# Two transformer layers in one kernel: first layers of the MLPs and feature projections as three rounded passes, biases added where results leave PSUM, row norms between MLPs on VectorE

**Trace summary.** How to read it: one execution, slowest core, us unless ns; L and a number is a source line. 1 busy time by engine, 2 the same in 40 slices (tenths; PEclk the granted TensorE clock), 3 DMA queues, 4 the chain that set the end, 5 groups by cost and what they waited for, 6 DMA issues and landing times.

```text
span 609.5 us, 10278 instructions
## 1 busy us (share of the span) xinstructions
PE 563.0 (92%) x3612; PEld 384.6 (63%) x3612; DVE 329.0 (54%) x907; ACT 333.2 (55%) x845; POOL 373.7 (61%) x515
## 2 busy tenths in 40 slices
PE   2858999999999999999999999899999989999994
PEld 1524556566656666565666566575757577869874
DVE  4536665757775668666576754202012136656743
ACT  2415666676766676666766666446262635462340
POOL 4215757566987667895768884275358684646622
PEclk9998999999999999999999999999999999999998
DMA  8311232222111111111111110000000000000001
GB/s 202 87 53 52 88 122 91 92 75 70 53 53 54 44 61 43 62 36 70 35 52 53 53 53 1 1 1 1 1 1 1 0 1 2 1 1 19 19 0 35
DMA packets 19340, 26.53 MB, mean 44 GB/s; under 512 B 3220, under 2 KB 10004, under 8 KB 19032
## 3 DMA queue, kind: packets, MB, share of 16 engines
q1 hardware_dynamic: 19288, 25.86, 13.1%
HBM read 8.03 MB, written 1.05 MB: 15 GB/s over the span
## 4 chain that ended last, share of the span: by engine, by line
PE 59%; POOL 18%; DVE 7%; DMA 6%; issue 5%; ACT 3%; DVEq 1%; SPq 1%; POOLq 0%; ACTq 0%
PE banks L1192 10%; PE banks L1023 10%; PE banks L1030 9%; PE banks L1069 8%; DMA rope_s<-rope_b 5%; POOL probs L407 5%; PE banks L1214 3%; POOL yc L416 3%; POOL xns L416 3%; PE banks L1080 3%; POOL k_rot L399 3%; PE banks L1238 2%; DVE rope_b L578 2%; PE banks L1012 2%; POOL x_sb L429 1%
## 5 line engine op out<-in xcount | busy, mean ns | idle before, releaser
L819 ACT ACTIVATE probs<-banks,negmax 128x512 f32<-128x512 f32 (+3 forms) x256 | 132.2, 525 | 65.4 <-DVE negmax L584 62.7
L407 POOL TENSOR_SCALAR probs<-probs,recip 128x512 f32<-128x512 f32 (+3 forms) x256 | 132.9, 535 | 51.8 <-DVE recip L590 51.7
L584 DVE TENSOR_REDUCE negmax<-banks 128x2 f32<-128x1024 f32 (+3 forms) x128 | 102.3, 820 | 61.8 <-PE banks L1023 61.7
L1030 PEld LDWEIGHTS banks<-ident,probs 128*128 128x128 f32 x640 | 69.1, 141 | 68.4 <-issue 39.3
L1030 PE MATMUL banks<-ident,probs 128*128 128x128 f32 x640 | 97.6, 283 | 5.8 <-POOL probs L407 4.2
L1023 PE MATMUL banks<-k_rot,q_rot 64*128 64x256 f32 (+3 forms) x512 | 96.7, 476 | 2.9 <-POOL k_rot L399 2.9
L1069 PE MATMUL banks<-pt,lat_tok 128*64 128x256 f32 (+3 forms) x512 | 76.0, 439 | 0.0
L399 POOL TENSOR_TENSOR q_rot<-rope_a,rope_s 128x512 f32<-128x512 f32 x32 | 40.8, 1275 | 49.6 <-DMA rope_s<-rope_b 49.5
L375 POOL TENSOR_TENSOR rstd<-vareps,minus_half 128x4 f32<-128x4 f32 x28 | 28.9, 1033 | 55.8 <-DVE vareps L535 55.6
L830 ACT COPY pt<-banks 128x512 f32<-128x512 f32 x64 | 38.0, 594 | 38.5 <-PE banks L1030 38.5
L578 DVE TENSOR_TENSOR rope_b<-banks,rope 128x512 f32<-128x512 f32 x64 | 44.0, 687 | 17.1 <-PE banks L1001 14.0
(11 more groups left out here) (152 smaller groups left out, 915.3 us busy)
## 6 DMA issues: line engine op xcount, KB each, us to landing
rope_s<-rope_b SPq DMA_DIRECT2D x128, 128.0 KB, 2.0
w<-in_w SPq DMA_DIRECT2D x2, 768.0 KB
rope<-in_rope SPq DMA_DIRECT2D x4, 256.0 KB, 10.4
we<-in_we SPq DMA_DIRECT2D x2, 512.0 KB
out_x<-x_sb SPq DMA_DIRECT2D x4, 256.0 KB, 2.4
x_sb<-in_x SPq DMA_DIRECT2D x1, 768.0 KB, 6.4
wqk_raw<-in_wqk SPq DMA_DIRECT2D x2, 384.0 KB, 11.9
wvu<-in_wvu SPq DMA_DIRECT2D x1, 512.0 KB, 7.4
```

The source lines that it names most:

```text
L407: last = nc.gpsimd.tensor_scalar(cols, cols, recip[:, par, k, u:u + 1], 1.0, ALU.mult, ALU.mult)
L584: V.tensor_reduce(negmax[:, par, k], score_ps[k % 2][:, :, 0:n], AX.X, ALU.max, negate=True).then_inc(max_done, 1)
L819: last = A.activation(probs[par][:, u, query_tile_at(j):query_tile_at(j + 1)], score_ps[k % 2][:, u, 0:P * (j + 1)], ACT.Exp, bias=negmax[ ...
L1030: last = tr(ps[:, at + (j - kt) * P:at + (j - kt + 1) * P], probs[m.parity(ahead)][:, u, query_tile_at(j) + kt * P:query_tile_at(j) + (kt ...
```

**Old kernel.**

| | us |
|---|---|
| median of three (612.18 to 612.74) | 612.51 |
| profiled execution, its own time | 611.34 |
| its span | 609.5 |
| TensorE busy in the span (granted clock 0.994 of full) | 563.0 (92%) |
| GpSimd, ScalarE, VectorE busy in the span | 373.7, 333.2, 329.0 |
| 420 to 440 us (MLP 1, features 0): TensorE, GpSimd, ScalarE, VectorE busy | 19.0, 9.9, 8.9, 1.4 of 20 |
| 480 to 500 us (MLP 3): the same | 17.7, 16.7, 9.9, 4.0 of 20 |
| 520 to 540 us (experts): the same | 19.6, 11.3, 10.3, 12.3 of 20 |
| one VectorE tensor_tensor of 128x512 f32 reading PSUM | 0.68 to 0.69 |

**Computes.**

```python
x = x + LN(attention0(LN(x)))      # 16 causal heads with a latent K/V
x = x + LN(mlps(LN(x)))
x = x + LN(feature_attention(LN(x)))
x = x + LN(experts(LN(x)))         # top 2 of 16 experts, and a shared one

def mlps(x, gate_w, w1, b1, w2, b2, sw1, sb1, sw2, sb2):   # 2 routed, 1 shared, hidden 512
    top1 = argmax(softmax(xf @ gate_w.T), axis=-1)
    masked = xf[None] * one_hot(top1, 2).T[:, :, None]
    h = relu(einsum('end,edh->enh', masked, w1) + b1[:, None, :])
    routed = (einsum('enh,ehd->end', h, w2) + b2[:, None, :]).sum(axis=0)
    return routed + relu(xf @ sw1 + sb1) @ sw2 + sb2

def feature_attention(x, Wq, bq, Wk, bk, Wv, bv, Wo, bo):   # 16 heads of 8
    q, k = exp(-square(x @ Wq + bq) / 2), exp(-square(x @ Wk + bk) / 2)
    coeff = sum over each head of q * k
    return (coeff * (x @ Wv + bv)) @ Wo + bo
```

**Modification.** The 48 first-layer products of the MLPs and the 12 feature projections, one f32 product each before, become three fp32r passes; inputs and weights are split into a rounded high part and a low part (the rest). The high parts of the inputs are copied out of PSUM by ScalarE, the low parts come from VectorE, the second expert's parts are differences. The MLP weights are split inside the attention stage, over three of its steps. The eight products of ones with a bias row, which put the biases into PSUM, go; VectorE adds the biases (held in all partitions) where it moves results from PSUM to SBUF, which ScalarE did before. The masking of the inputs by expert, and the centring and scaling of four of the sets of rows between MLPs with their residual adds, go from GpSimd to VectorE; the power that gives 1/std stays on GpSimd.

```diff
-        b2 = sb("b2", [P, NT * D])
-        bo = sb("bo", [P, NT * D])
+        b2 = sb("b2", [P, NMLP, D])
+        bo = sb("bo", [P, D])
         spread_f = sb("spread_f", [P, EC, P])
-        ones = sb("ones", [P, P])
...
+        w1_hi = sb("w1_hi", [D, NMLP, HID], F32R)
+        w1_lo = sb("w1_lo", [D, NMLP, HID], F32R)
...
-        xT_e = [sb(f"xT_e{i}", [P, S], scope=late) for i in range(2)]
+        xs_hi = [sb(f"xs_hi{i}", [P, S], F32R, late) for i in range(NMLP)]
+        xs_lo = [sb(f"xs_lo{i}", [P, S], F32R, late) for i in range(NMLP)]
+        yv = sb("yv", [P, NT, D], scope=late)
+        b2_sum = sb("b2_sum", [P, D], scope=late)
+        b2_all = sb("b2_all", [P, NT, D], scope=late)
+        bo_all = sb("bo_all", [P, NT, D], scope=late)
+        wqkv_hi = sb("wqkv_hi", [D, 3, D], F32R, late)
+        wqkv_lo = sb("wqkv_lo", [D, 3, D], F32R, late)
...
-        xT_b = sb("xT_b", [P, S], scope=late)
+        xb_hi = sb("xb_hi", [P, S], F32R, late)
+        xb_lo = sb("xb_lo", [P, S], F32R, late)
...
+                src = t[name]
+                if name == "b2":
+                    src = src[:, 0:D].partition_broadcast(P)
+                elif name == "bo":
+                    src = src[0, 0:D].partition_broadcast(P)
+                sp.dma_start(dst[rows], src).then_inc(late_in, 16)
...
-            nc.gpsimd.memset(ones[:], 1.0).then_inc(late_set, 1)
             nc.gpsimd.memset(disp_t[:].bitcast(F32), 0.0).then_inc(late_set, 1)
-            nc.gpsimd.memset(b2[:], 0.0).then_inc(late_set, 1)
-            nc.gpsimd.memset(bo[:], 0.0).then_inc(late_set, 1)
             nc.gpsimd.memset(spread_f[:], 0.0).then_inc(late_set, 1)
...
+                if W1_AT <= m.at < W1_AT + NMLP:
+                    i = m.at - W1_AT
+                    pool.wait_ge(w1_hi_done, i + 1)
+                    nc.gpsimd.tensor_tensor(w1_lo[:, i], w1[:, i], w1_hi[:, i].bitcast(F32),
+                                            ALU.subtract).then_inc(w1_lo_done, 1)
...
             def weights_split():
-                pool.wait_ge(we_hi_done, 2)
+                pool.wait_ge(we_hi_done, 3)
+                nc.gpsimd.tensor_tensor(wqkv_lo[:], wqkvo[:, 0:3], wqkv_hi[:].bitcast(F32), ALU.subtract).then_inc(we_lo_done, 1)
                 nc.gpsimd.tensor_tensor(we1_lo[:], we1[:], we1_hi[:].bitcast(F32), ALU.subtract).then_inc(we_lo_done, 1)
                 nc.gpsimd.tensor_tensor(ws12_lo[:], ws12[:], ws12_hi[:].bitcast(F32), ALU.subtract).then_inc(we_lo_done, 1)
 
-            def by_expert(c):
-
-                pool.wait_ge(first_done, c + 1)
-                for i in range(NT):
-                    last = nc.gpsimd.tensor_scalar(xm[:, i], xns[:, NT * c + i], first[:, i:i + 1], 1.0, ALU.mult, ALU.mult)
-                last.then_inc(xm_done, 1)
-                pool.wait_ge(xT_e0, c + 1)
-                nc.gpsimd.tensor_tensor(xT_e[1][:], xT[:], xT_e[0][:], ALU.subtract).then_inc(xT_e1, 1)
+            def second_high(c):
+                pool.wait_ge(xa_hi, c + 1)
+                pool.wait_ge(e0_hi, c + 1)
+                if c:
+                    pool.wait_ge(hid_ps, NMLP * HC * c)
+                nc.gpsimd.tensor_tensor(xs_hi[2][:], xs_hi[0][:].bitcast(F32), xs_hi[1][:].bitcast(F32),
+                                        ALU.subtract).then_inc(e1_hi, 1)
 
             def residual(n, c, done):
                 power(n)
@@ -488,14 +507,14 @@
                 pool.wait_ge(qk_done, c + 1)
                 nc.gpsimd.tensor_tensor(qkprod[:], qk[:, 0], qk[:, 1], ALU.mult).then_inc(prod_done, 1)
 
-            by_expert(0)
-            residual(ROWS_A[3], 3, x_added)
-            normed(ROWS_A[3] + 1, 3)
+            second_high(0)
+            power(ROWS_A[3])
+            power(ROWS_A[3] + 1)
             weights_split()
             for c in range(1, B):
-                by_expert(c)
-                residual(ROWS_B[c - 1], c - 1, x_added)
-                normed(ROWS_B[c - 1] + 1, c - 1)
+                power(ROWS_B[c - 1])
+                second_high(c)
+                power(ROWS_B[c - 1] + 1)
...
                 dve.wait_ge(gate_ps, c + 1)
-                V.tensor_copy(gsc[:], bank[1][:, 0:NT * 2].rearrange("p (i e) -> p i e", e=2))
-                dve.drain()
-                V.tensor_tensor(first[:], gsc[:, :, 0], gsc[:, :, 1], ALU.is_ge).then_inc(first_done, 1)
+                V.tensor_copy(gsc[:], bank[1][:, 0:NT * 2].rearrange("p (i e) -> p i e", e=2)).then_inc(gate_read, 1)
+                dve.drain()
+                V.tensor_tensor(first[:], gsc[:, :, 0], gsc[:, :, 1], ALU.is_ge)
+                dve.drain()
+                if c:
+                    dve.wait_ge(xe_ps, c)
+                for i in range(NT):
+                    last = V.tensor_scalar(xm[:, i], xns[:, NT * c + i], first[:, i:i + 1], 1.0, ALU.mult, ALU.mult)
+                last.then_inc(xm_done, 1)
+
+            def mlp_low(c):
+
+                dve.wait_ge(xa_hi, c + 1)
+                if c:
+                    dve.wait_ge(hid_ps, NMLP * HC * c)
+                V.tensor_tensor(xs_lo[0][:], bank[0][:], xs_hi[0][:].bitcast(F32), ALU.subtract).then_inc(xa_lo, 1)
+
+            def expert_low(c):
+                dve.wait_ge(e0_hi, c + 1)
+                if c:
+                    dve.wait_ge(hid_ps, NMLP * HC * c)
+                V.tensor_tensor(xs_lo[1][:], bank[0][:], xs_hi[1][:].bitcast(F32), ALU.subtract).then_inc(e0_lo, 1)
+                dve.drain()
+                V.tensor_tensor(xs_lo[2][:], xs_lo[0][:].bitcast(F32), xs_lo[1][:].bitcast(F32),
+                                ALU.subtract).then_inc(e1_lo, 1)
+
+            def biases():
+                V.tensor_tensor(b2_sum[:], b2[:, 0], b2[:, 1], ALU.add)
+                dve.drain()
+                for i in range(NT):
+                    V.tensor_tensor(b2_all[:, i], b2_sum[:], b2[:, 2], ALU.add)
+                    V.tensor_copy(bo_all[:, i], bo[:])
+
+            def mlp_output(n, c):
+                dve.wait_ge(mlp_ps, c + 1)
+                V.tensor_tensor(y_sb[:, c], bank[7][:], b2_all[:].rearrange("p i d -> p (i d)"), ALU.add).then_inc(mlp_out, 1)
+                dve.drain()
+                y_stats(n, c)
+
+            def feature_output(n, c):
+                dve.wait_ge(feat_ps, c + 1)
+                V.tensor_tensor(y_sb[:, c], bank[6][:], bo_all[:].rearrange("p i d -> p (i d)"), ALU.add).then_inc(feat_out, 1)
+                dve.drain()
+                y_stats(n, c)
+
+            def centred_rows(n, dst, src):
+                dve.wait_ge(rstd_done, LN1 + n)
+                for i in range(NT):
+                    last = V.tensor_scalar(dst(i), src(i), meanvar[n % 2][:, i, 0:1], rstd[n % 2][:, i:i + 1],
+                                           ALU.subtract, ALU.mult)
+                last.then_inc(centred, 1)
+
+            def rows(n, c):
+
+                centred_rows(n, lambda i: yv[:, i], lambda i: y_sb[:, c, i * D:(i + 1) * D])
+                dve.drain()
+                xs = x_sb[:, NT * c:NT * c + NT]
+                V.tensor_tensor(xs, yv[:], xs, ALU.add).then_inc(x_added, 1)
+                dve.drain()
+                row_stats(n + 1, lambda i: x_sb[:, NT * c + i])
+                centred_rows(n + 1, lambda i: xns[:, NT * c + i], lambda i: x_sb[:, NT * c + i])
+
+            def feature_low(c):
+                dve.wait_ge(xb_done, c + 1)
+                V.tensor_tensor(xb_lo[:], bank[0][:], xb_hi[:].bitcast(F32), ALU.subtract).then_inc(xb_low, 1)
...
+            mlp_low(0)
             choose(0)
-            dve.drain()
+            expert_low(0)
             y_stats(ROWS_A[3], 3)
+            rows(ROWS_A[3], 3)
             dve.wait_ge(late_in, LATE_IN)
             V.tensor_copy(spread[:], spread_f[:]).then_inc(late_set, 1)
-            x_stats(ROWS_A[3] + 1, 3, 4)
+            biases()
+            mlp_low(1)
+
             choose(1)
-            dve.wait_ge(mlp_out, 1)
-            y_stats(ROWS_B[0], 0)
-            x_stats(ROWS_B[0] + 1, 0, 5)
+            mlp_output(ROWS_B[0], 0)
+            expert_low(1)
+            rows(ROWS_B[0], 0)
+            mlp_low(2)
+            feature_low(0)
             weigh_values(0)
+
             choose(2)
-            dve.wait_ge(mlp_out, 2)
-            y_stats(ROWS_B[1], 1)
-            x_stats(ROWS_B[1] + 1, 1, 6)
-            dve.wait_ge(feat_out, 1)
-            y_stats(ROWS_C[0], 0)
+            mlp_output(ROWS_B[1], 1)
+            expert_low(2)
+            rows(ROWS_B[1], 1)
+            feature_output(ROWS_C[0], 0)
+            mlp_low(3)
+            feature_low(1)
             x_stats(ROWS_C[0] + 1, 0, 7)
             weigh_values(1)
...
+            mlp_output(ROWS_B[3], 3)
             expert_hidden(0, 0, 2)
             dispatch_low(0)
             expert_hidden(0, 2, 7)
             x_stats(ROWS_B[3] + 1, 3, 10)
             x_low(1)
             expert_hidden(0, 7, K)
-            dve.wait_ge(feat_out, 3)
-            y_stats(ROWS_C[2], 2)
```

(120 more changed lines are left out.)

**Outcome.** The kernel now needs 2.5% less time.

The changed kernel takes 596.68 us (median, 594.43 to 598.74) against 612.35 us of the kernel before on the same chips: ratio 0.9745, 95% interval 0.9698 to 0.9792, 15.7 us less. The profiled execution took 594.9 us.

A forecast was written before the change was run, and what follows sets the result against it. TensorE, busy nearly without a break, was taken to bound the MLPs and feature projections. Savings of 24.6 us, less 4 us for waits and 2 us for rounding and VectorE work, left 18.5 us: 594 us, between 587 and 602 us.

The forecast's parts named there:

- the 4.2 us that TensorE waited for GpSimd's rows: MLPs and projections: TensorE's wait for rows centred on GpSimd, 4.2 us, should end, since VectorE is mostly idle there.
- The prediction's other terms: TensorE work removed: first-layer products at most 9.6 us, feature projections 3.0 us, bias products 7.8 us.
- First layers: MLPs: 48 products fall from 0.90 us to about 0.70 us, or 0.75 us behind an f32 one; at most 9.6 us saved.
- late low parts, late copies and the ReLU: MLPs: low part 0.7 us late in three of four batches, copy wait 0.25 us, ReLU 687 ns; 4 us subtracted.
- Bias products: The eight products that put biases into PSUM, 0.86 us or 1.09 us each, vanish whole: 7.8 us saved.
- Projections: Feature projections: 12 f32 products of 1.01 us each become three rounded passes, saving 3.0 us.
- The allowances: Subtracted from the gain: 4 us for ReLU, low-part and copy waits; 2 us for weight rounding and added VectorE expert work.
- The rounding inside attention: Attention: splitting weights on ScalarE and GpSimd, priced at 2 us together with added VectorE work in the expert stage.
- The other side: MLPs: VectorE's queue, waiting for GpSimd's powers, delays low parts and dispatch 5 us a batch; rounding disturbs attention; 616 us; slower 0.04.

**Why the prediction was right, and where its terms were not.**

The forecast was 594 us within 587 to 602 us; the kernel takes 596.7 us against 612.35 us before. The main cause of the gain is that the row norms between the MLPs left GpSimd's queue while TensorE's work in the same stage shrank, and neither half carries it alone. The MLP stage took 120.9 us before. With only the norms moved it took 116.1 us (608.6 us in all). With only the rest of the change (passes, biases off TensorE, masking on VectorE) and the norms left on GpSimd it took 122.1 us, and the kernel 612.4 us: no gain. With both it takes 106.0 us.

**GpSimd's chain set the pace, a point priced too low.** The prediction took the 4.2 us that TensorE waited for GpSimd's rows as one term among four, to be added. Alone the move is worth about that (4.8 us in the stage). But in batch elements 1 to 3 of the kernel before, the way from the gate's products to the transposes of the normed rows took 17.8 to 17.9 us. It led through VectorE's compare, GpSimd's masking, the expert's transposes and copy, and then 12.8 us of GpSimd's work with VectorE's statistics in it (a subtraction, power, centring of the MLP's output, residual add, power, centring of the sum). TensorE's own work on that stretch was shorter: 16.7, 16.7 and 15.4 us with only the norms moved, where it no longer waited. Without the bias products and with passes it is 14.8, 14.7 and 13.3 us. GpSimd's chain stayed as long with passes in place of f32 products (19.6, 17.8 and 18.1 us), so what is saved between those two points turns into a wait: TensorE waited 10.9 us for GpSimd's rows in the kernel with passes and without bias products. The prediction's other terms, 20 us of less work, thus came to the full only because the move was made too; the sum came out near because both were in the diff.

A set of four centrings costs 3.13 us on GpSimd (0.79 us each). On VectorE in the changed kernel, timeline of the norms of batch element 1 (start us, us, engine, line):

```profile
444.19 0.69 DVE L747 TENSOR_TENSOR x_sb<-yv,x_sb 128x512 f32<-128x512 f32 x1
444.97 0.87 DVE L549 BATCH_NORM_STATS2 stats<-x_sb 128x6 f32<-128x128 f32 x4
446.62 1.01 POOL L392 TENSOR_TENSOR rstd<-vareps,minus_half 128x4 f32<-128x4 f32 x1 [3.38 <-DVE vareps L554]
447.67 1.12 DVE L738 TENSOR_SCALAR xns<-x_sb,meanvar,rstd 128x128 f32<-128x128 f32 x4 [1.12 <-POOL rstd L392]
```

Four centrings take 1.12 us there and the residual add 0.69 us instead of 1.28 us; the two trips to GpSimd for the power cost 1.0 us each and don't hold TensorE. The Trainium skill, "GPSIMD Engine Reference", section 4.1, advises VectorE for elementwise work and calls GpSimd about twice as slow for operations with two inputs and roughly at line rate for those with one. The add agrees (1.28 to 0.69 us); the centring, with one tensor input and two scalars for each partition, doesn't (0.79 to 0.28 us).

**First layers: right, with the loss that was subtracted.** At most 9.6 us were counted for 48 products at 0.2 us, and 4 us were taken off for late low parts, late copies and the ReLU: 5.6 us. The trace shows 5.4 us (44.20 to 38.78 us); undoing the passes alone cost the stage 4.1 us, as waits for VectorE went away. An f32 product takes 0.88 us and three passes in a row 0.70 us, so 0.18 us each. The pass behind an f32 product or a transpose holds up the next by 0.1 us, and in batch elements 1 to 3 the first expert's passes come 0.6 us late, for ScalarE's copy and VectorE's low part, as the prediction said in kind (it put 0.95 us).

**Bias products: right in kind, a little large.** 7.8 us were counted. The changed kernel lacks 6.3 us of them in the MLP stage and one more of 0.96 us among the experts, 7.3 us. The 1.09 us read from the chain for four of them is 0.94 to 0.96 us from start to start. Put back, with 0.86 to 0.96 us each, they lengthened the stage by 4.7 us only, as waits for VectorE went away behind them.

**Projections: wrong.** 3.0 us were counted for twelve. For the nine of the MLP stage the trace shows 0.2 us, and with all twelve back in f32 that stage took 0.3 us more. Each stands alone between f32 second-layer products, so each pays the slow first pass: 0.80 us from start to start instead of 0.75 us, against an f32 time of 0.91 to 0.97 us from start to start (the chain's 1.01 us had been counted for all twelve). And the first of each batch element takes 0.2 to 0.6 us more, as it waits for its low part.

**The allowances.** No trace shows TensorE waiting for ScalarE's 689 ns ReLU. VectorE's order did, once: at batch element 2 the MLP's rows and a feature output stood ahead of the low part of the next input, and TensorE waited 1.0 us. The rounding inside attention can't be priced: what stands ahead of the MLP stage took between 386 and 391 us in six traces with the same attention code, and 387.6 and 389.9 us in two traces without the rounding. The experts took 0.2 us more. With the 6 us subtracted, the forecast came to 18.5 us where 15.7 us were gained. That it lies so near is in part luck: the norms and the lighter TensorE work were priced as if they could be added, and that held only as both came together. Each by itself, the norms make the stage 4.8 us shorter and the rest makes it 1.2 us longer; both together make it 15.0 us shorter.

**The other side.** The strongest objection was that VectorE, waiting for GpSimd's powers between both norms, would hold TensorE by 5 us a batch element. The traced waits for VectorE's low parts come to 1.7 us in the whole stage (1.0, 0.4 and 0.3 us).

**What to carry to other kernels.**

Before pricing less work on the busiest engine, find the longest chain on a slow engine that runs beside it between two fixed points of a loop. Where the busiest engine already waits for that chain, were it only 1 us, no slack is left, and what is saved between the two points turns into waiting until the chain is shortened. Price the parts of a change together, then undo each alone; here one part was worth 4.8 us by itself and 16 us when it was taken out of the whole. A product rewritten as short passes pays where many stand in a row, and hardly where it stands alone between products of another type.

**What the runs showed of the hardware.**

- The waits cost more than their length. In the kernel with the norms left on GpSimd, TensorE waited 3.1, 3.1 and 4.7 us (10.9 us in all) in front of the row transposes, and its granted clock fell from 2.4 GHz to 1.2 GHz for 3.4 us behind the first two waits and for 6.8 us from near the end of the third on (means 0.83, 0.83 and 0.66 in windows of 10 us). Eleven useless products in those waits kept it at 1.00 and made the stage 3.8 us shorter. The waits of 1.0, 0.9 and 2.3 us in the kernel before left it at 1.00. The Trainium skill, "TensorE: Matmul & The Clock Gate", part 1, says that the clock is gated by how busy the engine has been, between these two levels; both levels and the direction agree.
- A centring on VectorE that ran beside a subtraction of two tiles on GpSimd took until that one had ended. In the changed kernel the first of four centrings of the MLP's output took 1.32 us and ended 0.1 us after GpSimd's subtraction; the others took 0.34 us each:

```profile
441.74 1.50 POOL L494 TENSOR_TENSOR xs_hi<-xs_hi 128x512 fp32r<-128x512 f32 x1
442.01 2.09 DVE L738 TENSOR_SCALAR yv<-y_sb,meanvar,rstd 128x128 f32<-128x128 f32 x4
```

  Four of them beside GpSimd's three subtractions of weights, 40 us earlier, took 4.82 us instead of 1.12 us (1.01, 2.40, 1.31 and 0.33 us, the first three about as long as one subtraction each):

```profile
401.00 0.99 POOL L485 TENSOR_TENSOR wqkv_lo<-wqkvo,wqkv_hi 128x384 fp32r<-128x384 f32 x1
401.06 4.82 DVE L738 TENSOR_SCALAR xns<-x_sb,meanvar,rstd 128x128 f32<-128x128 f32 x4 [1.12 <-POOL rstd L392]
401.95 2.36 POOL L486 TENSOR_TENSOR we_lo<-we,we_hi 128x1024 fp32r<-128x1024 f32 x1
404.28 1.26 POOL L487 TENSOR_TENSOR ws_lo<-ws,ws_hi 128x512 fp32r<-128x512 f32 x1
```

  The Trainium skill, "SBUF — State Buffer", section "SBUF: two separate sides", says that the two engines contend for one pair of ports and that the loser is blocked; the trace agrees in that each such centring ended 0.1 us after GpSimd's instruction. GpSimd's subtraction took 1.50 us instead of 1.27 us, but not for the centring: it took 1.47 to 1.49 us too with the norms on GpSimd, where VectorE's subtraction of the low parts alone ran beside its start.
- The same attention code ended at 385.9 to 391.3 us in six traces. TensorE's wait for GpSimd's normalised probabilities grows with it, from 2.6 and 3.3 us in the two shortest to 6.0 us in the longest. The trace of the changed kernel and that of the kernel with f32 first layers, 40 to 390 us:

```profile
PE banks L1111 <- POOL probs L421: 3.3, 9, 0.6
```

```profile
PE banks L1111 <- POOL probs L421: 6.0, 16, 0.6
```

  What tips it wasn't tried. It is why parts of a few microseconds were read here from the length of the MLP stage, which is the same to 0.1 us for the same code in its parts, and not from total times alone.
